# Gates and masks of two expert feed-forwards read as rows from DRAM; GpSimd gates, VectorE applies bias and mask

## The diff under test

In both routing stages VectorE writes gates (f32) and masks by expert, TensorE turns them with two f32 transposes for each array, ScalarE copies them out of PSUM, and a DMA stores them to DRAM as one row of 4096 tokens for each expert. In the first feed-forward the DMA queue of SyncE loads, for each chunk and expert, the gate row (f32) and the mask row (bf16) to all 128 partitions, into rings of four. GpSimd multiplies tokens by gates, three experts ahead, between its additions. The selector matmul and the bias matmul go; VectorE reads the third projection from PSUM, adds the bias of each partition and multiplies by the mask in one operation, which ScalarE's copy did before without them. The splitting of the bias into bf16 parts in the attention output stage goes. In the second feed-forward the mask of each pair comes to SBUF by DMA, two loads of 64 partitions each, a chunk ahead, and the matmul with the selector goes; the loops of SyncE are unrolled.

```diff
     g.consts_loaded = ctx.enter_context(nc.semaphore("consts_loaded"))
     g.qk_parts = nc.dram_tensor("qk_parts_dram", [2, 3, NG, D, GH, T], BF16).ap()
     g.heads = nc.dram_tensor("heads_dram", [B * H, CPB, 2 * D, CH], F32).ap()
+    g.gate_rows = nc.dram_tensor("gate_rows_dram", [8, N], F32).ap()
+    g.mask_rows = nc.dram_tensor("mask_rows_dram", [2, 8, N], BF16).ap()
...
 NE = 8
-ROUTE_STEPS = 23
+ROUTE_STEPS = 19
 HID = 128
 NSH = 2
-GROWS = 9 * NE
+ROW_RING = 4
+XM_RING = 4
+XM_AHEAD = 3
 
 
...
-            act.preload_act_table(ACT.Copy)
-            act.wait_ge(b3_in, 32)
-            act.activation(b3_part[:, 0, :], b3[:, :], ACT.Copy).then_inc(b3_rounded, 1)
-            act.wait_ge(b3_steps, 1)
-            act.activation(b3_part[:, 1, :], b3_rest[:, :], ACT.Copy).then_inc(b3_rounded, 1)
...
-
-        @block.gpsimd
-        def _(pool):
-
-            steps = Steps(pool, b3_steps)
-            pool.wait_ge(b3_rounded, 1)
-            steps.mark(pool.tensor_tensor(b3_rest[:, :], b3[:, :], b3_part[:, 0, :], ALU.subtract))
-            pool.wait_ge(b3_rounded, 2)
-            steps.mark(pool.tensor_tensor(b3_part[:, 2, :], b3_rest[:, :], b3_part[:, 1, :], ALU.subtract))
-            pool.wait_ge(b3_picked, 3)
-            steps.done(pool.tensor_tensor(b3_part[:, 0, :], b3_part[:, 0, :], b3_part[:, 1, :], ALU.add))
-            steps.done(pool.tensor_tensor(e.b3_rows[:, :, :].rearrange("r e h -> r (e h)"), b3_part[:, 0, :], b3_part[:, 2, :], ALU.add))
...
-    e.b1, e.b2 = (e.tensor(n, [P, NE], g.w[n]) for n in ("b1", "b2"))
-    e.sel = e.tensor("sel", [GROWS, NE, P], g.w["sel_gate"], BF16)
-    e.gT = ctx.enter_context(nc.sbuf_tensor("gT0", [GROWS, N], BF16))
-    e.b3_rows = ctx.enter_context(nc.sbuf_tensor("b3_rows_sb", [GROWS, NE, P], BF16))
+    e.b1, e.b2, e.b3 = (e.tensor(n, [P, NE], g.w[n]) for n in ("b1", "b2", "b3"))
...
+
+        @block.sync
+        def _(sp):
+            sp.wait_ge(stored, 1)
+            sp.dma_start(by_rows(g.gate_rows), gates[:, :, :]).then_inc(written, 16)
+            sp.wait_ge(stored, 2)
+            sp.dma_start(by_rows(g.mask_rows[0, :, :]), masks[:, :, :]).then_inc(written, 16)
+            sp.wait_ge(written, 32)
...
             pe.wait_ge(dve_steps, ROUTE_STEPS)
-            for n in range(NT):
-                last = pe.transpose(turned_bank(PS, n, GROWS), by_token[:, n, :], g.identb[:, :])
-                if n % 8 == 7:
-                    last.then_inc(turned, 1)
+            for which in range(2):
+                turn_rows(pe, PS, by_row[:, which, :, :], g.ident, 1 + which).then_inc(turned, 1)
...
             act.activation(s[:, :, :], tmp[:, :, :], ACT.Exp).then_inc(exp_done, 1)
-            for q in range(NT // 8):
-                act.wait_ge(turned, q + 1)
-                act.activation(w.gT[0:GROWS, q * 8 * P:(q + 1) * 8 * P], PS[0:GROWS, 1 + q, :].bitcast(BF16), ACT.Copy).then_inc(stored, 1)
-            act.wait_ge(stored, NT // 8)
+            for which, rows in enumerate((gates, masks)):
+                act.wait_ge(turned, which + 1)
+                act.activation(rows[:, :, :].rearrange("p a t -> p (a t)"), PS[:, 1 + which, 0:2 * P], ACT.Copy).then_inc(stored, 1)
+            act.wait_ge(stored, 2)
...
-            steps.done(dve.tensor_tensor(gate[:, :, :], s[:, :, :], mask[:, :, :], ALU.mult))
-            rows = lambda k: by_token[:, :, k * NE:(k + 1) * NE]
-            steps.done(dve.tensor_copy(rows(0), gate[:, :, :]))
-            steps.done(dve.tensor_tensor(gate[:, :, :], gate[:, :, :], rows(0), ALU.subtract))
-            steps.done(dve.tensor_copy(rows(1), gate[:, :, :]))
-            steps.done(dve.tensor_tensor(rows(2), gate[:, :, :], rows(1), ALU.subtract))
-            steps.done(dve.tensor_copy(by_token[:, :, 3 * NE:].rearrange("p n (k e) -> p n k e", e=NE),
-                                       mask[:, :, :].rearrange("p n (a e) -> p n a e", a=1).to_broadcast([P, NT, GROWS // NE - 3, NE])))
+            steps.mark(dve.tensor_tensor(by_row[:, 0, :, :].rearrange("p e n -> p n e"), s[:, :, :], mask[:, :, :], ALU.mult))
+            steps.done(dve.tensor_copy(by_row[:, 1, :, :].rearrange("p e n -> p n e"), mask[:, :, :]))
...
+def by_rows(dram):
+
+    return dram.rearrange("(f e) (n t) -> (e n) f t", f=2, t=P)
+
+
+def turn_rows(pe, PS, by_row, ident, bank):
+
+    half = NE // 2
+    for f in range(2):
+        last = pe.transpose(PS[:, bank, f * P:(f + 1) * P], by_row[:, f * half:(f + 1) * half, :].rearrange("p e n -> p (e n)"), ident[:, :])
+    return last
...
-        xm, h, x3s, prod = (sb(n, [P, 2, CH]) for n in ("xm", "h", "x3s", "prod"))
+        h, x3s, prod = (sb(n, [P, 2, CH]) for n in ("h", "x3s", "prod"))
+        xm = sb("xm", [P, XM_RING, CH])
+        gate_row, mask_row = sb("gate_row", [P, ROW_RING, CH]), sb("mask_row", [P, ROW_RING, CH], BF16)
...
+        @block.sync
+        def _(sp):
+            for c in range(NCH):
+                for e in range(NE):
+                    q, r, tokens = NE * c + e, e % ROW_RING, slice(c * CH, (c + 1) * CH)
+                    if q >= ROW_RING:
+                        sp.wait_ge(xm_ready, q - ROW_RING + 1)
+                    sp.dma_start(gate_row[:, r, :], g.gate_rows[e:e + 1, tokens].to_broadcast([P, CH])).then_inc(gate_in[r], 16)
+                    if q >= ROW_RING:
+                        sp.wait_ge(x3_stored, 1 + q - ROW_RING + 1)
+                    sp.dma_start(mask_row[:, r, :], g.mask_rows[0, e:e + 1, tokens].to_broadcast([P, CH])).then_inc(mask_in[r], 16)
+
         @block.gpsimd
         def _(pool):
             pool.sem_inc(summed, 1)
 
-            def chunk(c, k):
-                for e in range(1, NE):
-                    pool.wait_ge(summed, (NE - 1) * c + e)
-                    pool.wait_ge(prod_ready, 2 + NE * c + e + 1)
-                    pool.tensor_tensor(yT[:, k, :], yT[:, k, :], prod[:, e % 2, :], ALU.add).then_inc(summed, 1)
-            chunks(pool, chunk)
+            def gated(q):
+                c, e = divmod(q, NE)
+                pool.wait_ge(gate_in[e % ROW_RING], row_turn(c, e))
+                if q >= XM_RING:
+                    before, of = divmod(q - XM_RING, NE)
+                    pool.wait_ge(x3_done, 1 + NS * before + of + 2)
+                pool.tensor_tensor(xm[:, e % XM_RING, :], xnT[:, c * CH:(c + 1) * CH], gate_row[:, e % ROW_RING, :], ALU.mult).then_inc(xm_ready, 1)
+
+            for q in range(XM_AHEAD):
+                gated(q)
+            for c in range(NCH):
+                for e in range(NE):
+                    if NE * c + e + XM_AHEAD < NE * NCH:
+                        gated(NE * c + e + XM_AHEAD)
+                    if e > 0:
+                        pool.wait_ge(summed, (NE - 1) * c + e)
+                        pool.wait_ge(prod_ready, 2 + NE * c + e + 1)
+                        pool.tensor_tensor(yT[:, c % 2, :], yT[:, c % 2, :], prod[:, e % 2, :], ALU.add).then_inc(summed, 1)
 
...
-                        act.wait_ge(x3_done, 1 + NS * c + s + 1)
-                        act.wait_ge(prod_ready, NE * c + e + 1)
-                        act.activation(x3s[:, e % 2, :], PS[:, X3 + s % 2, :], ACT.Copy).then_inc(x3_stored, 1)
...
-                def gated(e):
-                    dve.wait_ge(gate_done, NE * c + e + 1)
-                    dve.wait_ge(x3_done, 1 + NS * c + e)
-                    dve.tensor_tensor(xm[:, e % 2, :], xnT[:, bass.ds(c * CH, CH)], PS[:, GATE + e % 2, :], ALU.mult).then_inc(xm_ready, 1)
+                def third(e):
+                    dve.wait_ge(x3_done, 1 + NS * c + e + 2)
+                    dve.wait_ge(mask_in[e % ROW_RING], row_turn(c, e))
+                    dve.wait_ge(prod_ready, NE * c + e + 1)
+                    dve.scalar_tensor_tensor(x3s[:, e % 2, :], PS[:, X3 + (e + 1) % 2, :], b3[:, e:e + 1], mask_row[:, e % ROW_RING, :],
+                                             ALU.add, ALU.mult).then_inc(x3_stored, 1)
...
-                gated(0)
                 shared(0)
-                gated(1)
-                for e in range(2, NE):
-                    gated(e)
-                    product(e - 2)
+                third(0)
+                for e in range(1, NE):
+                    third(e)
+                    product(e - 1)
                     if before and e == 3:
                         finish(c - 1)
                     if before and e == 4:
                         stats(c - 1)
-                product(NE - 2)
                 product(NE - 1)
                 shared(1)
...
-                def gate(e):
-                    pe.wait_ge(xm_ready, NE * c + e + 1)
-                    pe.matmul(PS[:, GATE + e % 2, :], sel[:, e, :], gates, start=True, stop=True).then_inc(gate_done, 1)
...
-                def third(s, w, rhs, bias=None):
+                def third(s, w, rhs):
                     pe.wait_ge(*two_before(c, s, x3_stored, hid_ready))
-                    last = pe.matmul(PS[:, X3 + s % 2, :], w, rhs, start=True, stop=bias is None)
```

(139 more changed lines are left out.)

10 lines of the change are left out of this document (removed).

## The program it belongs to

```python
def _L0_ffn_ref(...):                      # 8 experts, top 2, hidden width 128
    scores = softmax(xt @ gate_w.T)
    weights, idx = top_k(scores, 2)
    xs = xt[:, None, :] * weights[:, :, None]
    for e in range(8):
        mask = (idx == e)
        h  = silu(xs @ w1[e].T + b1[e])
        x2 = h @ w2[e].T + b2[e]
        x3 = xs @ w3[e].T + b3[e]
        y += sum(x2 * x3 * mask, over the two choices)
    z = (silu(xt @ sw1.T) * (xt @ sw2.T)) @ sw3.T
    return y + z

def _L1_ffn_ref(...):                      # 8 experts, top 2, hidden width 64
    scores = sigmoid(xf @ gate_w.T + lb_bias)
    topw, topi = top_k(scores, 2); topw /= topw.sum(-1)
    for e in range(8):
        sel = token has chosen e
        wmean = mean of topw over the tokens that chose e
        out += where(sel, mlp_e(xf) * wmean, 0)
    return out + shared_mlp(xf)
```

## Baseline

| | |
|---|---|
| time, median of 3 runs | 1579.98 us (1579.91 to 1580.32) |
| profiled execution, its own time | 1579.82 us |
| its span in the profile | 1578.0 us |
| TensorE busy | 1248.7 us (79%) |
| VectorE busy | 1171.5 us (74%) |
| ScalarE busy | 727.4 us (46%) |
| GpSimd busy | 506.3 us (32%) |
| routing of the first layer | first VectorE operation at 546.57, last one (of the cast of masks) starts at 557.18 and takes 0.96 |
| first feed-forward | about 564 to 808 us of the span |
| second feed-forward | about 1457 to the end |
| attention output, VectorE product L860 | 8 of 512 columns, median 692 ns, longest 2365 ns (starts 507.12, while GpSimd works on L851 of the bias splitting) |

### One profiled run, no edit

The page is one execution under the profiler, slowest core; times in us unless marked ns, Lnnn a source line. Parts: engine busy times, 40 slices in busy tenths (PEclk is TensorE's granted clock), DMA queues, the critical chain, the costliest instruction groups (busy, mean ns, idle before and its releaser), DMA issues. The chain is left out here.

```text
span 1578.0 us, 23831 instructions
## 1 busy us (share of the span) xinstructions
PE 1248.7 (79%) x7728; PEld 585.0 (37%) x7728; DVE 1171.5 (74%) x1342; ACT 727.4 (46%) x1121; POOL 506.3 (32%) x371
## 2 busy tenths in 40 slices
PE   4917999999985679999978767667666766666998
PEld 2402333333333534444533212222222222246565
DVE  5838999999954534444456789999999999984444
ACT  2504999999994143333336763323323323302221
POOL 2310001011002212233242256667666766622000
PEclk9956999999997579999988869999999999995999
DMA  3321111111104200000010022212212212100000
GB/s 89 137 74 36 64 45 54 51 56 57 37 21 118 68 0 1 0 0 0 0 27 0 4 69 80 79 58 76 80 66 76 70 66 80 53 1 27 14 13 27
DMA packets 45554, 74.01 MB, mean 47 GB/s; under 512 B 8983, under 2 KB 24999, under 8 KB 45479
## 3 DMA queue, kind: packets, MB, share of 16 engines
q1 hardware_dynamic: 44776, 72.26, 14.1%
q10 hardware_dynamic: 702, 0.73, 0.2%
HBM read 59.47 MB, written 13.11 MB: 46 GB/s over the span
## 5 line engine op out<-in xcount | busy, mean ns | idle before, releaser
L1586 POOL TENSOR_TENSOR ms_ch<-xnT,ms_c_rows 128x1024 f32<-128x1024 f32 x128 | 307.8, 2406 | 156.9 <-DVE xnT L1555 130.1
L611 DVE TENSOR_REDUCE att_found<-PS 128x2 f32<-128x1024 f32 (+2 forms) x288 | 333.4, 1219 | 19.9 <-PE PS L690 17.9
L666 ACT ACTIVATE att_prob<-PS 128x512 f32<-128x512 f32 x576 | 313.4, 596 | 28.3 <-PE PS L712 15.3
L1555 DVE TENSOR_TENSOR_SCAN xnT<-ms_decay,PS 128x1024 f32<-128x1024 f32 x128 | 285.2, 2269 | 0.0
L1533 ACT ACTIVATE ms_decay<-m_dt,m_a 128x1024 f32 x128 | 146.7, 1148 | 300.2 <-DVE xnT L1555 300.2
L1495 PE MATMUL PS<-ms_ch,ident_sb 128*128 128x512 f32 x512 | 265.3, 644 | 5.9 <-DVE m_u L1561 3.3
L1488 PE MATMUL PS<-m_bc,m_w_sel_b 96*128 96x512 bf16 (+1 forms) x256 | 83.9, 413 | 149.7 <-DVE xnT L1555 142.5
L731 PE MATMUL PS<-att_prob,att_v 128*32 128x256 f32 (+1 forms) x2560 | 182.2, 371 | 3.0 <-ACT att_out L655 2.8
L1550 DVE TENSOR_TENSOR PS<-ms_dtu,PS 128x1024 f32<-128x1024 f32 x128 | 150.9, 1215 | 16.0 <-PE PS L1488 15.6
L690 PE MATMUL PS<-kr,qr 55*128 55x128 bf16 (+4 forms) x1152 | 121.0, 291 | 41.4 <-DMA qr<-page_q 27.6
L1495 PEld LDWEIGHTS PS<-ms_ch,ident_sb 128*128 128x128 f32 x512 | 105.2, 207 | 101.8 <-issue 78.0
(11 more groups left out here) (209 smaller groups left out, 1594.1 us busy)
## 6 DMA issues: line engine op xcount, KB each, us to landing
ms_c_rows<-c_rows_dram SPq DMA_DIRECT2D x64, 512.0 KB, 3.6
qk_parts_dram<-qkv_parts SPq DMA_DIRECT2D x48, 128.0 KB, 1.8
heads_dram<-att_out SPq DMA_DIRECT2D x16, 256.0 KB, 2.5
qr<-qk_parts_dram SPq DMA_DIRECT2D x32, 96.0 KB
qr<-qk_parts_dram SPq DMA_DIRECT2D x96, 32.0 KB
kr<-qk_parts_dram SPq DMA_DIRECT2D x96, 32.0 KB
kr<-qk_parts_dram SPq DMA_DIRECT2D x32, 96.0 KB
X<-x SPq DMA_DIRECT2D x4, 512.0 KB, 6.0
```

Source lines behind the costliest of these rows:

```text
L611: dve.tensor_reduce(found[:, :, pair, first:first + (n - 1) * step + 1:step], PS[:, bank:bank + 2, :].rearrange("p r (w n) -> p r w n", w= ...
L666: act.activation(prob[:, step % PROB_RING * GH + h, :], PS[:, SCORE_BANK + unit % SCORE_RING, :], ACT.Exp, scale=float(D) ** -0.5).then_in ...
L1555: dve.tensor_tensor_scan(h[:, k, half, :], decay[:, k, half, :], inputs(half), 0.0, ALU.mult, ALU.add).then_inc(scanned, 1)
L1586: pool.tensor_tensor(ch[:, half, :], h[:, r % 2, half, :], c_rows[:, r, :], ALU.mult).then_inc(ch_ready, 1)
```

## Forecast, written ahead of the run

TensorE was taken to set the pace in the first feed-forward. Gains of 28 + 7 + 1.5 + 1.5 = 38 us gave 1542 us; with 1 us allowed for a later first gate, 1543 us was predicted, range 1537 to 1554.

## Timing with the edit

Change in run time: -2.5%.

The changed kernel takes 1541.51 us (median of 4 runs, 1538.25 to 1544.02) against 1580.15 us before (4 runs, 1579.91 to 1581.53). The ratio is 0.9753, with a 95% interval of 0.9728 to 0.9777: 2.5% faster, 38.6 us. The profiled execution took 1539.18 us, its span is 1537.4 us.

What follows compares the result with a forecast made beforehand.

Steps and rivals of the forecast that it cites:

- the step that carried the sum: First feed-forward: two short matmuls gone from each expert step, 0.22 us each, 64 x 0.44 = 28 us.
- GpSimd would keep up: First feed-forward: 15 GpSimd operations of 1.27 us, 19 us a chunk, beside a TensorE chunk of about 26.7 us.
- Four buffers would cover the row loads: First feed-forward: rows need 384 KB a step, 150 GB/s; four buffers cover a landing 3.6 us after issue.
- a late first gate: Start of the first feed-forward: an allowance of 1 us for the first gate coming later.
- the strongest rival of the forecast: First feed-forward: row pairs served one after another, 3.6 us a step, 37 us more, about 1607 us; slower had chance 0.04.
- The small terms: Second feed-forward 32 x 0.22 = 7 us, routing net 1 to 2 us, attention output 1.5 us.

Runs made afterwards that it cites:

- without reloads: Changed kernel, first feed-forward loading only the first four gate and mask rows and using them for all experts and chunks; 1542.63 us, ratio 0.9750.
- the change in its first half alone: Changed kernel with the second routing and feed-forward as before, so only attention output, first routing and first feed-forward changed; 1552.27 us, ratio 0.9820.

## Review

### Why the prediction was right, and where a step of it was off

The forecast was 1543 us with a range of 1537 to 1554, and 1541.5 was measured. The mechanism was right; that the total came so close is partly luck, as the last paragraph of this section shows.

**The main cause.** TensorE sets the pace of both feed-forwards, and the change takes short matmuls out of its stream: a gate broadcast and a bias matmul of 72 rows in each of 64 expert steps, and a mask matmul in each of 32 steps of the second feed-forward. Each was counted at 0.22 us by the distance between the starts of its neighbours, not at its length of 0.38 us. This was the step that carried the sum, and it held. The expert step went from 3.02 to 2.58 us and the seven later chunks of the first feed-forward from 214.4 to 190.1 us, which is 24.3 us, or 3.47 a chunk; 8 x 0.44 = 3.52 was forecast. (A chunk itself was taken at 30.2 us, to become 26.7; it took 30.6 and became 27.0.) With the two short matmuls put back as mere filler, read by nothing, those chunks took 214.0 us and the kernel 1567.5 us, 26 us more than the changed one. The relief of ScalarE (busy 6.7 of 27 us a chunk, before 11.2 of 30) and the new places of gating and masking were worth 0.3 us in seven chunks beside that.

**GpSimd would keep up.** The forecast was 15 operations of 1.27 us, 19 us in a chunk. It was 18.70 us in 27.04, and GpSimd let TensorE wait only where it itself waited for rows, but for 1.6 us at its last addition (1.5 before). VectorE, forecast at about 15 us, had 14.74. Its bias-and-mask operation takes 749 to 752 ns, with GpSimd at work beside it, and the same kind of operation from PSUM takes 742 to 751 ns in the second feed-forward, where GpSimd does nothing: it is not held up. The Trainium skill, page "SBUF — State Buffer", section "Who interferes with whom", says that a VectorE operation with at most one input in SBUF does not contend with GpSimd, outside the modes that use two ports. The new operation reads PSUM and one SBUF row, and its 749 to 752 ns agree with that rule.

**Four buffers would cover the row loads: this step failed in the first chunk.** The forecast was that 384 KB of rows a step, 150 GB/s, would come in time, because one load of another stage lands in 3.6 us; it allowed 1 us for a late first gate and nothing else. In the steady chunks a gate row landed in 3.3 us. In the first chunk gate rows took 9.2 us, the loads moved 132 GB/s, and TensorE's steps were 3.06 us on average, paced by them. So the first chunk took 30.6 us, where it took 30.4 before and should have lost 3.5. The shortfall is 3.7 us, and the term for it was 1. With all row loads but the first four pairs left out it took 28.3 us, 2.3 less, and its steps fell to 2.58 us as soon as the first four pairs had come. Rows from a tensor written long before (32.0 us), other columns of DRAM (31.2 us) and six loads ahead of the stage (31.7 us) did not help; the reason for the low rate is open. This was the strongest rival of the forecast, each pair of rows served after the last at 3.6 us, in a milder form (3.06 us a pair) and for one chunk of eight.

**The small terms.** The second feed-forward gained 7.6 us in the profiled executions (116.1 to 108.5), forecast at 7; with its change undone alone it took 115.1. A part of the 7.6 is TensorE's clock at the start of the stage: 1.2 GHz for the first 5.5 us before and for 3.9 us in the changed kernel. Five further kernels with this second feed-forward, which had 1.2 GHz for 5.5 to 6.0 us, took 109.3 to 109.6 us, so like for like it gained 6.5 to 6.8. The VectorE product that now reads two SBUF tensors takes 0.69 us there, as it did from PSUM. The eight small loads of a chunk take 0.60 us each to issue, 4.8 us together where 4 were estimated, off the path. Routing was forecast to gain 1 to 2 us and gained 3.3 (42.9 to 39.6): VectorE's part is 2.2 us shorter, and the four transposes, the copy and the stores of rows are done 1.1 us sooner than 32 transposes and four copies were; the wait for the stores was over-estimated, and the first gate came no later (4.1 us from the stage's first matmul to the first expert matmul, 4.2 before). The attention output was forecast at 1.5 and the start of the second normalization came 1.3 us sooner: the VectorE product that once took 2365 ns beside GpSimd's splitting of the bias now takes 693 at most. The Trainium skill, page "SBUF — State Buffer", section "Who interferes with whom", says that a VectorE operation with two SBUF inputs contends with a GpSimd operation that reads SBUF. The 2365 ns beside GpSimd's addition and the 693 ns without it agree with that.

**A term that was not in the forecast.** The scan layer, with the same code, took 602.9 us before and 599.0 us in the profiled execution of the changed kernel. In six more kernels with this change or most of it, it took 596.7, 602.0, 603.0, 603.0, 603.3 and 603.4 us. Nearly all of the difference is idle time of VectorE, which was busy for 578 to 580 us of it in every kernel. The largest part is one wait, for TensorE's selector matmul of that layer (first line before, second line changed):

```profile
engine line waited for: us in total, times, longest us
DVE PS L1550 <- PE PS L1488: 15.6, 12, 1.3
DVE PS L1550 <- PE PS L1488: 11.7, 9, 1.3
```

In each of the eight kernels every such wait of 1.2 to 1.3 us comes right behind a stretch in which the granted clock was down to 0.50, which is 1.2 GHz. One of them in the kernel before (a window, with the granted clock as third number from its end, and VectorE's operation):

```profile
1010.00:1013.00 3.00, 3.00 (x5) 1.33 (x4) 2.97 (x2) 1.98 (x2) 2.18 (x1) 0.50 0.29 91
...
1014.28 1.23 DVE L1550 TENSOR_TENSOR PS<-ms_dtu,PS 128x1024 f32<-128x1024 f32 x1 [1.31 <-PE PS L1488]
```

Four matmuls of the layer took 3.18 us in that stretch and 1.88 us after it. There were 12 such waits in the six kernels with 602.0 us and more, and 9 in the two with 599.0 and 596.7; three of them are 3.9 us, which is the gain of the changed kernel's scan layer. So this gain goes with where the granted clock fell and not with work that the change took out. That is read from the traces and was not tried by a run, and what sets these places is open.

The times of the changed kernel (1538.25, 1539.18, 1543.85, 1544.02) fall into two pairs some 5 us apart, where the kernel before spread by 1.6 us in four runs and 3.3 us in seven later ones. Three such waits more or less would make most of that step, but one execution of each kernel was profiled, so this is not shown. Row loads in the feed-forward are not the cause, since without reloads the times still spread over 3.8 us.

**How near the sum came.** The profile gives the touched stages 1.3 (attention output), 3.3 (routing), 24.3 (first feed-forward, from its first matmul to the next normalization) and 7.6 us (second feed-forward), 36.5 together, where 37 was forecast. That is two misses that nearly cancel: the first feed-forward gave 2.7 us less than the 27 forecast for it (28 for the short matmuls, 1 off for a late first gate), and the other three gave 2.2 us more than the 10 forecast for them. The median gained 38.6, about 2 us more than the touched stages did, and the scan layer is the only untouched stage that moved by as much.

### What to carry to other kernels

Where TensorE has no idle time, price a matmul that goes by the distance between its start and the next one's, and check that every engine that takes over its work has time to spare over a whole chunk: for the seven steady chunks that sum was right within 2% here. A landing time read from single loads in another stage need not hold when a stage starts with many loads at once (3.6 us was read, 9.2 us came), so look at the landing times in the first chunk apart from the steady ones. When a change moves the time by 2%, compare the stages and not only the totals: an untouched stage moved by 4 us here; it hid the gain of the kernel without reloads and inflated the loss of the one with the change in its first half alone. Where two executions of an untouched stage differ, compare the granted clock in them.

### What the runs showed of the hardware that was not expected

- Broadcasting loads of rows (256 KB and 128 KB to 128 partitions) moved about 90 to 140 GB/s in the first 20 us of the stage, in every kernel that loaded them throughout, and 244 to 298 GB/s in the five us from 585 on, with the same shapes. Six loads of 256 KB alone moved 270 in one window of 5 us. The reason is open.
- In that phase the issue of one DMA on SyncE took up to 1.5 us, where it takes 0.32 to 0.43 in the steady chunks:

```profile
561.16 0.43 SPq L1021 DMA_DIRECT2D f_mask_row<-mask_rows_dram  x1
561.63 1.39 SPq L1018 DMA_DIRECT2D f_gate_row<-gate_rows_dram  x1
...
563.07 1.43 SPq L1021 DMA_DIRECT2D f_mask_row<-mask_rows_dram  x1
```

- A stage with no changed instruction took between 596.7 and 603.4 us in eight profiled executions. Where TensorE's granted clock fell to 0.50 for a few us, VectorE, which set the pace, lost 1.2 to 1.3 us at each of 9 or 12 places.
